# Middle values split before the next chunk's Silu, result banks copied by two engines, and late weights split outside the attention

**Profiler page.** One profiled execution on the slowest core, in us unless ns is written; L12 is line 12 of the kernel. 1 busy time (PEld: TensorE's weight loads), 2 busy tenths in 40 slices (PEclk: granted clock), 3 DMA queues, 4 the chain that ended last, 5 costly groups with the idle time before them and its releaser, 6 DMA issues.

```text
span 581.5 us, 12069 instructions
## 1 busy us (share of the span) xinstructions
PE 509.9 (88%) x3724; PEld 360.5 (62%) x3739; DVE 378.1 (65%) x797; ACT 336.2 (58%) x647; POOL 269.2 (46%) x347
## 2 busy tenths in 40 slices
PE   5596789999998987887788999999999999999970
PEld 3463456756665555433566777778777777777640
DVE  5336558988877854696477777766666666665451
ACT  1220678878888983573676666645555455545430
POOL 5106464656457461103125555655566555644244
PEclk9986799999999996898999999999999999999995
DMA  6557656766777433662646667665454445544223
GB/s 220 183 161 195 222 154 203 232 190 195 229 206 197 147 115 106 214 200 75 163 111 136 145 140 153 100 152 85 94 99 77 82 83 100 91 74 65 28 28 45
DMA packets 88090, 79.89 MB, mean 137 GB/s; under 512 B 49176, under 2 KB 73368, under 8 KB 87896
## 3 DMA queue, kind: packets, MB, share of 16 engines
q1 hardware_dynamic: 76512, 63.38, 38.9%
q0 software_dynamic: 11520, 15.74, 16.3%
HBM read 49.08 MB, written 22.41 MB: 123 GB/s over the span
## 4 chain that ended last, share of the span: by engine, by line
PE 62%; DVE 11%; DMA 9%; ACT 7%; issue 6%; SPq 3%; POOL 2%; ACTq 0%; POOLq 0%; DVEq 0%
PE bank L1404 25%; PE bank L1420 13%; PE bank L1237 4%; PE bank L1191 4%; DMA x_parts<-WE 3%; PE bank L1223 3%; DVE FB L1134 2%; DVE FB L1130 2%; PE bank L1431 2%; PE bank L1246 2%; PE bank L1272 2%; PE bank L1260 2%; ACT FB L843 2%; PE bank L1205 2%; PE bank L1284 2%
## 5 line engine op out<-in xcount | busy, mean ns | idle before, releaser
L1404 PE MATMUL bank<-FB,WE 128*128 128x0 bf16 x1440 | 187.4, 280 | 3.2 <-issue 3.2
L1404 PEld LDWEIGHTS bank<-FB,WE 128*128 x1440 | 136.2, 98 | 32.8 <-issue 2.6
L668 POOL DMA_INDIRECT out<-FB,slot_tok x60 | 95.9, 1598 | 113.4 <-DVE FB L1140 107.4
L1130 DVE TENSOR_TENSOR FB<-FB,bank 128x512 f32<-128x512 f32 x120 | 82.4, 687 | 100.4 <-ACT FB L843 86.2
L843 ACT ACTIVATE FB<-bank 128x512 f32<-128x512 f32 x120 | 71.6, 598 | 121.7 <-PE bank L1404 106.4
L1420 PE MATMUL bank<-FB,WE 128*128 128x0 bf16 x720 | 104.3, 280 | 9.4 <-DVE FB L1134 7.2
L659 POOL DMA_INDIRECT FB<-x_parts,slot_tok x60 | 61.7, 1029 | 69.0 <-DVE slot_tok L1106 31.2
L1420 PEld LDWEIGHTS bank<-FB,WE 128*128 x720 | 62.5, 97 | 40.5 <-issue 24.6
L1134 DVE TENSOR_TENSOR FB<-FB 128x512 bf16<-128x512 f32 x120 | 82.1, 685 | 0.1
L592 POOL TENSOR_TENSOR WE<-FB,WE 128x256 bf16<-128x256 f32 x104 | 67.8, 679 | 22.1 <-ACT WE L699 22.1
L849 ACT ACTIVATE FB<-FB 128x512 bf16<-128x512 f32 x120 | 74.8, 623 | 0.5 <-issue 0.3
(11 more groups left out here) (175 smaller groups left out, 629.6 us busy)
## 6 DMA issues: line engine op xcount, KB each, us to landing
FB<-w SPq DMA_DIRECT2D x26, 512.0 KB, 5.3
WE<-w SPq DMA_DIRECT2D x44, 256.0 KB
WE<-q_parts SPq DMA_DIRECT2D x32, 200.0 KB
WE<-x SPq DMA_DIRECT2D x16, 256.0 KB, 4.9
q_parts<-FB SPq DMA_DIRECT2D x32, 128.0 KB
x_parts<-WE SPq DMA_DIRECT2D x20, 128.0 KB, 4.0
out<-WE SPq DMA_DIRECT2D x20, 128.0 KB, 5.0
q_parts<-WE SPq DMA_DIRECT2D x16, 128.0 KB
```

The lines of the kernel that those rows point to most:

```text
L668: pool.indirect_dma_start(out=out, out_offset=bass.IndirectOffsetOnAxis(ap=slot_tok[:, c:c + 1].bitcast(U32), axis=0), in_=y_sb[c % 2], in ...
L1130: nc.vector.tensor_tensor(hid[k % 2], hid[k % 2], up_bank[k % 2][1][:, :], ALU.mult).then_inc(h_ready, 1)
L1404: ins = nc.tensor.matmul(to, wf[:, bass.ds(at + o, P)], xgT[s % 2][:, 2 * part + kc, :].shape_from_register(long[s % 2]), start=(z == 0), ...
```

**Old kernel.**

| What | Value |
|---|---|
| median time | 582.47 us |
| the profiled execution's own time | 583.37 us |
| its span | 581.5 us |
| TensorE (PE) busy | 509.9 us, 88% |
| VectorE (DVE) busy | 378.1 us, 65% |
| ScalarE (ACT) busy | 336.2 us, 58% |
| the matmuls of one `up` (12 records seen), around 420 us | 1.49 us |
| the 6 matmuls of one `down`, around 420 us | 0.83 us |
| first `up` of slot 0 starts | 279.13 us |

**Computes.**

```python
x = x + xattn(layernorm(x), ctx)          # x: 8 x 256 x 256; differential attention, 16 heads, 77 context rows
# the feed-forward part, T = 2048 tokens, 8 experts, two per token
x = layernorm(x).reshape(-1, 256)
probs = softmax(x @ gate_w.T); w, idx = top_k(probs, 2); w = w / sum(w)
for each expert e:                        # gate_up 2048 x 256, down 256 x 1024
    g, u = split(x @ gup[e].T, 2)
    acc += combine[:, e] * (silu(g) * u @ dn[e].T)
```

**Modification.** ScalarE splits off the high part of chunk k - 1 before the Silu of chunk k, and VectorE the low part of k - 1 before the product of k. The two result banks of a slot are copied by ScalarE and VectorE, one each, on semaphores of their own. TensorE does no units within attention; after it 19 are left (3, 10, 4, 1, 1) of 17 before, so NU goes from 22 to 19 and 25 late pieces are split in the slots: one in every chunk 1 to 7 of slot 0, then three a slot (chunks 2, 3 and 6), the 25th in chunk 54, which is chunk 6 of slot 6. `park_in` and its place in SyncE's program are unchanged.

```diff
--- before.py
+++ after.py
@@ -50,8 +50,9 @@
 ATT = [*range(EARLY * NCH), E * NCH - 2, E * NCH - 1]
 LATE = [(n, half * CH // 2) for n in range(EARLY * NCH, E * NCH - 2) for half in range(2)]
 LSTG = 4
-UNITS = (2, 10, 3, 1, 1)
-NU = sum(UNITS) + 5
+UNITS = (3, 10, 4, 1, 1)
+NU = sum(UNITS)
+FILL = [*range(1, FC), *(FC * s + c for s in range(1, E) for c in (2, 3, 6))]
 JL = 4
 RG = 4
 
@@ -290,7 +291,7 @@
         hi_ready = sem("hi_ready")
         lo_ready = sem("lo_ready")
         d_mm = sem("d_mm")
-        yT_ready = sem("yT_ready")
+        yT_ready = [sem(f"yT{kc}_ready") for kc in range(KC)]
         yt_mm = sem("yt_mm")
         y_ready = sem("y_ready")
         dve_step = sem("dve_step")
@@ -533,9 +534,6 @@
                 if kind == "OO" and TPB * b + i == TT - TPB - 2:
                     for j in range(LSTG):
                         load_late(j)
-                if kind == "OX" and TPB * b + i == TT - TPB:
-                    for j in range(LSTG, 2 * LSTG):
-                        load_late(j)
                 if kind == "OX":
                     sp.wait_ge(x2l_ready, TPB * b + i + 1)
                     sp.dma_start(xs[r:r + P, :], x2s[:, i].rearrange("p s n -> p (s n)")).then_inc(x2_out[i], 16)
@@ -557,8 +555,8 @@
                 sp.wait_ge(late_lo, len(LATE) - NU)
                 sp.dma_start(WE[:, E - 1, 2 * W1N:EW], wd).then_inc(parked_in, 16)
 
-            due = [max(0, 2 * (j - NU - LSTG + 1)) for j in range(len(LATE))]
-            for j in range(2 * LSTG, NU):
+            due = [FILL[j - NU - LSTG] if j >= NU + LSTG else 0 for j in range(len(LATE))]
+            for j in range(LSTG, NU):
                 load_late(j)
             for s in range(NS - 1):
                 if s == E - 2:
@@ -799,22 +797,6 @@
                 if kind == "H" and piece_of(b, i) is not None:
                     hi_part(piece_of(b, i))
 
-                if (kind, n) == ("XH", TT - 3):
-                    late_hi_part(0)
-                    late_hi_part(1)
-                if (kind, n) == ("SQ", TT - 1):
-                    difference(0)
-                if (kind, n) == ("C2", TT - 3):
-                    late_hi_part(2)
-                if (kind, n) == ("OC", TT - 1):
-                    difference(1)
-                    late_hi_part(3)
-                if (kind, n) == ("C2", TT - 2):
-                    difference(2)
-                if (kind, n) == ("XH", TT - 2):
-                    late_hi_part(4)
-                if (kind, n) == ("XH", TT - 1):
-                    difference(3)
 
             def xgT_copy(s, half):
                 act.wait_ge(xgt_mm, SUB * s + 2 * half + 2)
@@ -823,9 +805,10 @@
                 nc.scalar.activation(xgT[s % 2][:, :, 2 * half * P:2 * (half + 1) * P].rearrange("p c (i n) -> p i c n", i=2),
                                      in_bank[:, :].bitcast(BF16).rearrange("p (i c n) -> p i c n", i=2, c=4), ACT.Copy).then_inc(xgT_ready, 1)
 
-            late_hi_part(5)
-            for j in range(4, NU):
-                if j == 5:
+            late_hi_part(0)
+            late_hi_part(1)
+            for j in range(NU):
+                if j == 1:
                     act.wait_ge(route_d, 1)
                     nc.scalar.activation(r_exp, r_diff, ACT.Exp).then_inc(route_a, 1)
                 if j == NU - 2:
@@ -852,20 +835,19 @@
                 act.wait_ge(d_mm, FC * (s + 1))
                 if s > 0:
                     act.wait_ge(yt_mm, 2 * s)
-                for kc in range(KC):
-                    nc.scalar.activation(yT[:, kc, :], y_bank[kc][:, :], ACT.Copy).then_inc(yT_ready, 1)
+                nc.scalar.activation(yT[:, 0, :], y_bank[0][:, :], ACT.Copy).then_inc(yT_ready[0], 1)
 
             act.wait_ge(idx_ready, 1)
             for s in range(NS):
                 for c in range(FC):
                     k = FC * s + c
-                    silu(k)
                     if k > 0:
                         hidden_hi(k - 1)
+                    silu(k)
                     if c == 1 and s > 0:
                         yT_copy(s - 1)
-                    if k % 2 == 1 and NU + k // 2 < len(LATE):
-                        late_hi_part(NU + k // 2)
+                    if k in FILL[0:len(LATE) - NU]:
+                        late_hi_part(NU + FILL.index(k))
             hidden_hi(FC * NS - 1)
             yT_copy(NS - 1)
 
@@ -1133,6 +1115,12 @@
                 dve.wait_ge(hi_ready, k + 1)
                 nc.vector.tensor_tensor(hT[k % 3][:, 1, :], hid[k % 2], hT[k % 3][:, 0, :], ALU.subtract).then_inc(lo_ready, 1)
 
+            def yT_copy(s):
+                dve.wait_ge(d_mm, FC * (s + 1))
+                if s > 0:
+                    dve.wait_ge(yt_mm, 2 * s)
+                nc.vector.tensor_copy(yT[:, 1, :], y_bank[1][:, :]).then_inc(yT_ready[1], 1)
+
             def result(c):
                 dve.wait_ge(yt_mm, c // 2 + 1)
                 if c >= 2:
@@ -1147,16 +1135,19 @@
             for s in range(NS):
                 for c in range(FC):
                     k = FC * s + c
-                    hidden(k)
                     if k > 0:
                         hidden_lo(k - 1)
-                    if k % 2 == 0 and k > 0 and NU + k // 2 - 1 < len(LATE):
-                        late_lo_part(NU + k // 2 - 1)
+                    hidden(k)
+                    if c == 1 and s > 0:
+                        yT_copy(s - 1)
                     if c in (4, 5, 7) and s > 0:
                         result(SUB * (s - 1) + (4, 5, 7).index(c))
                     if c == 0 and s > 1:
                         result(SUB * (s - 1) - 1)
+                    if k in FILL[0:len(LATE) - NU]:
+                        late_lo_part(NU + FILL.index(k))
             hidden_lo(FC * NS - 1)
+            yT_copy(NS - 1)
             for c in range(SUB * (NS - 1) - 1, NTP):
                 result(c)
 
@@ -1331,8 +1322,6 @@
                     turned(x2[:, i, :], x2_ready, n, x2t_mm, 7, x2T_ready)
                 if kind == "LG":
                     product(x2T, x2T_ready, n, gate_sb, E, lg_mm, 5, lg_ready)
-                if (kind, n) in (("PJ", TT - 2), ("OT", TT - 1), ("LG", TT - 3), ("X2", TT - 2), ("X2", TT - 1)):
-                    differences(1)
 
             differences(UNITS[0])
             pe.wait_ge(route_m, 1)
@@ -1388,12 +1377,12 @@
                     else:
                         for i in range(2):
                             pe.wait_ge(xg_turned[i], 32 * s)
-                    if s == EARLY:
-                        pe.wait_ge(diff_ready, NU)
                     if EARLY < s < E:
                         pe.wait_ge(late_lo, min((s - EARLY + 1) * 2 * NCH, len(LATE)) - NU)
                     if s == E - 1:
                         pe.wait_ge(parked_in, 16)
+                if k == 1:
+                    pe.wait_ge(diff_ready, NU)
                 if k >= 2:
                     pe.wait_ge(h_ready, k - 1)
                 terms = [(kc, wpart, part) for kc in range(KC) for wpart, part in ((0, 0), (0, 1), (1, 0))]
@@ -1411,7 +1400,7 @@
                 pe.wait_ge(lo_ready, k + 1)
                 for kc in range(KC):
                     if c == 0 and s > 0:
-                        pe.wait_ge(yT_ready, KC * (s - 1) + kc + 1)
+                        pe.wait_ge(yT_ready[kc], s)
                     to = y_bank[kc][:, :].shape_from_register(long[s % 2])
                     for wpart, part in ((0, 0), (0, 1), (1, 0)):
                         o = 2 * W1N + wpart * W2N + c * D + kc * P
@@ -1422,7 +1411,8 @@
                 ins.then_inc(d_mm, 1)
 
             def turned_result(s, half):
-                pe.wait_ge(yT_ready, KC * (s + 1))
+                for kc in range(KC):
+                    pe.wait_ge(yT_ready[kc], s + 1)
                 if 2 * s + half > 0:
                     pe.wait_ge(y_ready, 2 * (2 * s + half))
                 for i in range(2):
```

**After the run.** Change in run time: +1.1%.

The changed kernel takes 588.37 us (median of 16 runs, 584.16 to 593.25) against 582.13 us for the kernel before in the same comparison (577.46 to 584.65): a ratio of 1.0114, 95% interval 1.0082 to 1.0147, so 6 us slower. A ratio leaves out the runs that are over 1.5% above the fastest of the same kernel (two of the 16 here, one of the four with the late transfer further down), while a median has them all. The profiled execution has a span of 586.0 us against 581.5.

What follows compares the result with a forecast made beforehand. TensorE was taken to bound the kernel from about 320 us, short handoffs between engines before that. From 582.5 us, 11 us of gains and a 14 us stall gave 585.5; predicted 585 us, range 575 to 592.

Steps and rivals of the forecast that it cites:

- The wait before slot 7: Before slot 7: TensorE stands still about 14 us for the parked transfer, two transposes, a gather and two more transposes.
- a collision: Before slot 7: 1 us added to the wait because the row path collides with the parked transfer.
- The new order: In the slots: late splits and bank copies leave the cycle Silu, product, low part; 6 us gained of 8.3 idle.
- Two engines on the result banks: At the kernel's end: the two result copies run side by side, 0.6 us gained.
- Units out of attention: Tail of attention: five units leave, 4.5 us gained; two more units behind attention fit the waits of routing.

**Why the direction and the time were right, and which steps were wrong.**

The time was forecast at 585 us, slower than 582.5, with 575 to 592 as its range; it is 588.37 us. The forecast summed 11 us of gains and a new wait of 14 us. The main cause of the outcome is that wait: TensorE stands still for 12.35 us before slot 7, and comes back at half clock. Of the gains one is a loss, one is several times too large, and one came in large part where none was counted, so that the closeness of the total is partly luck.

- **The wait before slot 7: right.** The forecast said that the last late split moves to chunk 54, that the parked transfer stands ahead of slot 7's transposes in SyncE's program and waits for that split, and that two transposes, a gather and two more transposes then take 14 us. In the changed kernel the first two tiles are turned 5.79 us after the first issue (5.9 counted), gather and last transposes take 7.23 us (8.3 counted) and 0.67 us are hidden (1 counted); that leaves the 12.35 us, and the 1 us counted for a collision is not needed. With the transfer late and nothing else changed the kernel before went from 582.9 to 595.8 us (11.5 us by the ratio), and its slots from 285.3 to 299.8 us. With the splits ended at chunk 43 the changed kernel went from 588.4 to 578.1 us. With the transfer issued behind slot 7's transposes, still in chunk 54, the wait was 6.03 us and the time 583.1 us. The Trainium skill, page "DMA: Bandwidth & Descriptors", section "Anatomy of one DMA — SWDGE (gpsimd) path", says that DMA engines wait on no semaphore and that the issuing sequencer does it before dispatch. The trace agrees: SyncE issued the first transpose 0.42 us behind the transfer (397.37 and 396.95), after having issued nothing since 376 us.
- **A part of its size was not seen.** The 14 us were put together without the clock. TensorE stood still and came back at the lower clock: granted 0.50 from 408 to 416 us, that is 1.2 of 2.4 GHz, with `up` at 2.78 us against 1.50 and `down` at 1.52 against 0.83, 2.0 us for these two groups. The 2.0 us left out and the 1.65 us by which the wait was counted too long nearly cancel, which is luck. The measured cost in the slots is 14.5 us in the kernel before and 12.7 us in the changed one.
- **The new order: the sum near, the place wrong.** The step is that the low and high parts of a chunk are split before the next chunk's Silu and product. The forecast had TensorE as the bound from about 320 us on, and counted 6 us of gain in the first four slots, of the 8.3 us in which TensorE was idle there. The order alone brought 7.3 us (575.60 against 582.88) and a second time 8.1 us (575.26 against 583.38). But only 1.3 to 2.0 us of it lie in the first four slots (3.1 us in the changed kernel, whose splits are denser there); 2.6 us lie between chunks 32 and 55 and 2.6 us between chunks 64 and 96, where the trace before shows TensorE busy 29.6 of 30 us. So TensorE alone did not set the pace there: at the same granted clock 30 us hold 249 matmuls with the new order and 238 before. TensorE's waits for the low part that the trace shows went from 6.3 to 2.6 us.
- **Two engines on the result banks: wrong.** The step counted 0.6 us of gain, from two copies that run side by side at the end. The two traces that differ in this part alone show 4.6 us of loss, 3.0 in the slots and 1.6 in the tail; the run times of the same two kernels, on different chips and each set against the kernel before, put it at 7.9 us, about 3 either way. In the slots VectorE's copy comes behind the product, which it also has to do, and the next `down` and `up` come later; that this is the whole of the 3.0 us is not shown. In four later slots, where nothing is split, two copying engines cost 0.9 to 2.0 us. In the tail the copy stands ahead of a result that was done before it otherwise. In the changed kernel the copy is at 568.02, that result at 568.63 and its scatter at 569.38; with ScalarE alone the result is at 552.18, its scatter at 553.39 and the copy at 553.49. TensorE's wait for a free turned bank is 3.88 us in the former, 2.52 in the latter. A warning was in the trace before: VectorE was busy 378.1 us and ScalarE 336.2, so work went from the engine with more room to the one with less.
- **Units out of attention: mis-sized.** 4.5 us were counted for the five units, TensorE's products for late weights, that leave the end of attention, and nothing for the two more behind it. In the two profiles the first `up` is 3.3 us earlier, but kernels with the same program differ there by up to 6.4 us. Measured from the last gate product ahead of the first unit, the stretch to the last gate product is 1.2 to 3.1 us shorter without the units, the one from there to the first `up` is 1.5 us longer on average, and 0.7 us of gain is left (59.7 against 60.4 us, four traces each). Units and denser splits together brought 3.6 us side by side (571.68 against 575.26), so most of it is the splits and scatter.

The sum by differences of traces: order -7.8 us (spans, 573.7 - 581.5), units and splits -3.7 (spans, 570.0 - 573.7), copies +4.6 and late transfer +12.6 (slots +12.7, tail -0.1; both from the first `up` on), together +5.7 us. Measured: +6.2 us between the medians and +4.5 between the two spans. Gains of 11.5 us were there, near the 11 forecast but of another make, and the copies took 4.6 of them back.

**What to carry to other kernels.**

Before work that ends a wait is moved to later, look at what stands behind that wait in the same issuing program: here a transfer that was a slot ahead of need came to stand, by the move of one split from chunk 44 to 54, in front of the rows of the next slot, with a chain of transposes and a gather that took 13.0 us (397.37 to 410.39). Putting it behind them is only half the cure, since its own 7 us then show; ending the work earlier removes both. A stretch in which TensorE is shown busy all the time is not proof that TensorE sets its pace: count the matmuls in it. A copy given to a second engine pays only where that engine is free at that moment, and the end of the kernel is a place to look. Work that is moved out of one stretch is to be priced where it goes as well.

**What the runs showed of the hardware that was not expected.**

- Standing still costs twice: the wait itself, and the half clock behind it. After 6.0 us without a matmul (the transfer behind the rows) as after 12.4 us the granted clock was 0.50, and the first `up` took 2.78 us against 1.50 in both. The Trainium skill, page "TensorE: Matmul & The Clock Gate", section "What's actually happening", says that activity releases the throttle and idleness brings it back; the stretches of the changed kernel agree:

```profile
396.00:408.00 12.00, 2.03 (x19) 1.54 (x16) 2.25 (x4) 1.92 (x4) 3.92 (x4) 0.78 0.55 144
408.00:412.00 4.00, 1.61 (x8) 1.16 (x9) 1.08 (x2) 0.00 (x0) 3.28 (x3) 0.50 0.84 130
412.00:416.00 4.00, 4.00 (x20) 2.75 (x19) 1.77 (x3) 1.23 (x2) 1.90 (x2) 0.50 0.73 129
416.00:420.00 4.00, 4.00 (x36) 3.45 (x35) 2.44 (x4) 2.42 (x4) 3.39 (x3) 0.95 0.40 68
```

- The same shows where attention ends, in the kernel before and in the changed one:

```profile
220.00:240.00 20.00, 15.76 (x68) 10.28 (x60) 8.68 (x27) 8.28 (x21) 3.83 (x10) 0.74 0.42 129
```

```profile
220.00:240.00 20.00, 15.62 (x55) 10.91 (x53) 11.41 (x37) 5.57 (x16) 3.09 (x8) 0.55 0.46 152
```

  The granted clock of this stretch was 0.74, 0.83, 0.83 and 0.96 in the four kernels with units there, and 0.50, 0.55, 0.57 and 0.65 in the four without. The last gate product but one (4 small matmuls) took 0.51 us in each of the first four and 1.02 in each of the others; again the kernel before and the changed one:

```profile
237.74 0.51 PE L1260 MATMUL bank<-WE 128*128 128x8 f32 x4
```

```profile
234.33 1.02 PE L1251 MATMUL bank<-WE 128*128 128x8 f32 x4 [0.47 <-ACT WE L752]
```

  Part of what the units took they gave back as clock.
- A transfer of 1 MB that shared the DMA engines with two gathers and a scatter landed 6.7 us after its issue:

```profile
WE<-w_parts SPq DMA_DIRECT2D x1, 1024.0 KB, 6.7
```
